# Gamma and beta of nine norms folded into weights, and one pair's pooled rows summed inside the other pair's mixture

## The chip, the cores and the metric

One Trainium2 chip, all 8 of its cores, each running the same program on its own data. The time is device microseconds of the slowest core, from the first to the last instruction with what lies around them; less is better.

## What is computed

Four sequences of 750 rows of 64 go through a tower of nine layers. Each core takes one sequence as its own (two cores share one, each for half of its output rows), but the heads of a later layer need a residual of all four, so each core computes the first layers for all four sequences, in two pairs. What matters here:

```python
h = pool(x)                        # 9 rows each weighted by a softmax of their scores, summed: 742 rows
h = h + relu_attention(norm(h))
h = h + mixture(norm(h))           # 8 routed experts of width 256, and a shared one
normed = (c - mean) / sqrt(var + 1e-5) * ln_g + ln_b        # "memory"
h = h + x + normed @ Wo + bo                                # x: the layer's input, itself a norm of h
...
for i in range(4):                 # the inner transformer
    h = layernorm(x, ln1_g[i], ln1_b[i])
    x = x + linear_attention(h @ Wq[i], h @ Wk[i], h @ Wv[i]) @ Wo[i] + bo[i]
    h = layernorm(x, ln2_g[i], ln2_b[i])
    x = x + gelu(h @ W1[i] + b1[i]) @ W2[i] + b2[i]
```

## The kernel before

Rows are tiled by 124, six tiles a sequence, twelve a pair. The program is a series of blocks (`with self.block()`); within one each engine has its own queue and they meet at semaphores, and between two blocks all engines meet at a barrier, so nothing overlaps across it. `first_sequences` runs, for pair 0 and then pair 1, `window_pool`, `relu_attention`, `first_mixture`, `memory` and `add_residuals`. `own_sequence` then does the rest for one sequence, the four `inner_layer`s late in it.

`keep(pe, us)` (L443) issues `us / 0.107` bf16 products of zeros that nobody reads; it stands wherever TensorE would sit idle. All of them are L446.

`norm` (L458) is one block: DVE takes statistics (L489, L492), ScalarE the root, DVE centres (L498) and multiplies (L504), the last two in halves of the tiles. TensorE then transposes tile by tile (L565), ScalarE and DVE copy the transposed tiles out, and products with the weights follow (`jobs`, L633). With gamma and beta DVE multiplies and adds once more over all tiles (L523, L526), and each transpose waits for all of that:

```python
last.then_inc(s["sum_even"] if scaled else s["normed"], e - a)      # L505, each half of L504
pe.wait_ge(s["normed"], nt if scaled else t + 1)                    # L562, ahead of tile t
```

`keep` ahead of the transposes is longer with them, too: 0.7 + 0.3 nt, and 0.1 nt more for each of gamma and beta. Ten executions of such a norm concern the change: one in `memory` for each pair (12 tiles, L1945) and two in each of four `inner_layer`s (6 tiles, L2540 and L2613). The transposed rows have a row of ones below, so that the weights' last row adds a bias.

`window_pool` (L1423) turns the input rows, computes scores (L1457 to L1501), takes their softmax, and in a last block sums the weighted windows. There DVE multiplies tiles 6 to 11 and then 2 to 5 by their probabilities (L1524), POOL tiles 0 and 1; TensorE sums tiles 6 to 11 (L1545) and DVE the rest with one strided reduction (L1533). `keep` of 3.4 us stands before and of 3.0 us behind TensorE's products. The pair's windows lie in one buffer, `windows`; SP asks for the second pair's rows and windows in the norm of the first pair's attention.

`gated_mixture` (L1689) runs 72 products of 372 tokens by 128 hidden values for a pair. For each n TensorE does two matmuls (L1719), ScalarE the gelu (L1775), DVE multiplies by the expert's gate (L1789), and TensorE adds the result to the output (L1737). The gate is spread over partitions by one matmul for two n (L1726). TensorE works in batches of four n: the first matmuls of a batch, then the second ones of the batch before, for which it waits until DVE has done all four. The gate matmul of a batch's second two waits for DVE's four of the batch before as well, as it has two banks. There are four banks for the gelu's input and eight buffers for its output. At n = 44 DVE copies a finished part out (L1784).

In `memory` a block (L1880) does the last products, DVE's scans and ScalarE's sines; DVE's cast L1921 needs ScalarE's last sine. In `inner_layer` norm 1 is followed by one block of linear attention (L2549) whose `keep` of 2.1 us stands before TensorE's wait for the exponentials (L2588 to L2591). A block ahead of the four layers has POOL's memsets and a `keep` of 0.9 us (L2910 to L2925).

Of the kernel before, what the change touches and what calls it, by code (L numbers as in the profile page):

```python
# [32 lines left out]
ALU = mybir.AluOpType  # L33
# [80 lines left out]

def constants():
# [31 lines left out]
def layout(i):  # L147
# [33 lines left out]
    w["h1_g"], w["h1_b"] = _rows(i["L1_attn_ln_g"]), _rows(i["L1_attn_ln_b"])  # L181
# [86 lines left out]
    for l in range(DEPTH):  # L268
        at = 0
        for a in (i["L3_attn_Wq"][l], i["L3_attn_Wv"][l], i["L3_attn_Wk"][l], aug(i["L3_attn_Wo"][l], i["L3_attn_bo"][l]),  # L270
                  aug(i["L3_attn_W1"][l], i["L3_attn_b1"][l]),
                  i["L3_attn_W2"][l].reshape(2, 128, D).transpose(1, 0, 2).reshape(128, -1), aug(np.zeros((D, D), np.float32), i["L3_attn_b2"][l]),
                  _rows(i["L3_attn_ln1_g"][l]), _rows(i["L3_attn_ln1_b"][l]), _rows(i["L3_attn_ln2_g"][l]), _rows(i["L3_attn_ln2_b"][l])):
            lw[l, :a.shape[0], at:at + a.shape[1]] = a
            at += a.shape[1]
# [13 lines left out]
        "jobs_ready", "jobs_done", "jobs_done_a", "jobs_done_d", "cuts_ready", "maxima_placed", "rows_cleared_0", "rows_cleared_1"]  # L289
# [56 lines left out]
class Tower:  # L346
# [1076 lines left out]
    def window_pool(self, b):  # L1423

        s, X9, SC = self.s, self.X9, self.ST2[:, 0:self.nt * WIN]
# [94 lines left out]
        x4 = X9.rearrange("p t (w c) -> p t w c", c=D)  # L1520
        own, shared = NT, 2
        with self.block() as block:
# [3 lines left out]
            @block.vector  # L1526
            def _(dve):
                self.wait_windows(dve, b)
                weigh(dve, own, self.nt).then_inc(s["mask_ready"], 1)
                weigh(dve, shared, own).then_inc(s["probs_ready"], 1)  # L1530
                dve.wait_ge(s["probs_ready"], 1)
                dve.wait_ge(s["centred"], 1)
                dve.tensor_reduce(self.H[:, 0:own], X9[:, 0:own].rearrange("p t (w c) -> p t c w", c=D), AX.X, ALU.add).then_inc(s["sum_ready"], 1)  # L1533
# [19 lines left out]
            @block.scalar  # L1553
            def _(act):
                act.wait_ge(s["pv_ready"], 1)
                act.activation(self.H[:, own:], self.bank(0)[0:P, 0:(self.nt - own) * D].rearrange("p (t d) -> p t d", d=D), ACT.Copy)\
                   .then_inc(s["copied_a"], 1)

# [130 lines left out]
    def gated_mixture(self, into, src, gate, hidden, hidden_bias, out_w, bias, experts, parts):  # L1689
# [21 lines left out]
        with self.block() as block:  # L1711
# [66 lines left out]
            def _(dve):  # L1778
                link = self.chain(dve, s["step_dve"])
                for n in range(N + 1):  # L1780
                    if n in ended_at and ended_at[n] % 2:
                        h = ended_at[n]
                        dve.wait_ge(s["pv_ready"], per_part * (h + 1))
                        dve.tensor_copy(self.QT[:, cols(h)], O(h)).then_inc(s["copied_d"], 1)  # L1784
                    if n == N:
                        break
                    dve.wait_ge(s["hidden_act"], n + 1)
                    dve.wait_ge(s["scores_ready"], n // 2 + 1)
                    dve.tensor_tensor(G(n), G(n), B(n // 2), ALU.mult).then_inc(s["hidden_used"], 1)  # L1789
                for a in range(0, nt, NT):  # L1790
# [4 lines left out]
    def first_mixture(self, b):  # L1795
# [12 lines left out]
                     tuple((L * q + a, n) for q in range(self.seqs) for a, n in EVEN))  # L1808
# [59 lines left out]
    def memory(self, b):  # L1868
# [10 lines left out]
        with self.block() as block:  # L1879
# [65 lines left out]
        self.norm(self.Y, self.A, self.nt, D, 1e-5, gamma=self.w("h1_g"), beta=self.w("h1_b"), turned=self.C1,  # L1945
                  jobs=[("t", self.wx("h1_o"), self.C1, self.A, None)])
# [580 lines left out]

    def load_layer(self, sp, l, i, sem):
# [3 lines left out]
    def inner_layer(self, l, i):  # L2532
# [7 lines left out]
        self.norm(self.R, self.X, NT, D, 1e-5, gamma=W[0:P, 704:768], beta=W[0:P, 768:832],  # L2540
                  loads=(lambda sp: self.load_layer(sp, l + 1, 1 - i, s["loaded"]), 16), turned=self.XT,
                  jobs=[("c", W[:, 128:192], xt, self.KT, None), ("t", W[:, 0:128], xt, self.QV, None)])
# [7 lines left out]
        with self.block() as block:  # L2550
# [26 lines left out]
            def _(act):  # L2577
# [35 lines left out]
        self.norm(self.R, self.X, NT, D, 1e-5, gamma=W[0:P, 832:896], beta=W[0:P, 896:960], turned=self.XT)  # L2613
        self.mixture(self.R, self.XT, None, 128, lambda e, c: ([W[:, 256 + 128 * c:384 + 128 * c]],), None,
# [131 lines left out]
def first_sequences(t):  # L2746
# [14 lines left out]
    t.MB = t.sb("mixture_bias_parts", [128, 2, D], F32R)  # L2761
    t.XR = t.sb("input_rows", [ROWED, t.seqs, RUN * D])
# [42 lines left out]

    for b in range(NSEQ // PAIR):
        t.window_pool(b)
        t.relu_attention(b)
        t.first_mixture(b)
        t.memory(b)  # L2810
        t.add_residuals()


def own_sequence(t, out):
# [88 lines left out]
    with ExitStack() as last:  # L2903
        t.ctx = last
        t.QV = t.sb("inner_queries_values", [P, NT, 2 * D])
        t.XS = t.sb("own_token_parts", [128, LO], F32R)
# [75 lines left out]
```

## Time and profile before

| | us |
|---|---|
| median of 3 runs | 1798.47 (1797.78 to 1808.74) |
| the profiled execution | 1797.16 |
| its span, core 3, the slowest | 1795.5 |
| spans of the eight cores | 1788.5 to 1795.5 |
| TensorE busy on core 3 | 1580.7 (88%) |
| of that `keep` (L446) | 306.3 |
| DVE, ScalarE, POOL busy | 1056.1, 761.3, 102.4 |

A row of the timeline gives start, busy time or length in us, engine, line, operation, what is written and read, how many instructions are merged in it, and in brackets the engine's idle time before it and what ended that. PEld is TensorE's weight load, PEq its queue; L431 is the barrier between blocks. A matmul of fp32 shows as two records. The granted clock is TensorE's, 1.00 for 2.4 GHz and 0.50 for 1.2.

### The profile page before, as it was taken

The numbers are of one execution on the slowest core, as the hardware profiler recorded it, in microseconds if no ns is written. First come the engines' busy times: TensorE is split into PE (matmuls) and PEld (weight loads), VectorE is DVE, ScalarE is ACT, GpSimd is POOL, SyncE is SP. The second block draws the span as 40 slices with busy tenths as digits, with TensorE's granted clock in tenths as the row PEclk, the third lists the DMA queues.
The fourth block names the chain that finished last, engine by engine and source line by source line (L and its number), as shares of the span: only waits on it lengthen the run. The fifth ranks groups of instructions, "written<-read, shape, count | busy, mean of one in ns | idle before, by whom it ended". The sixth has DMA issues, their size and how long they took to land. (4 is left out here: it accounts for less than half of the span.)

```text
span 1795.5 us, 31918 instructions; the slowest of 8 cores (1788.5 to 1795.5 us)
## 1 busy us (share of the span) xinstructions
PE 1580.7 (88%) x8813; PEld 1120.1 (62%) x8813; DVE 1056.1 (59%) x3281; ACT 761.3 (42%) x1497; POOL 102.4 (6%) x302
## 2 busy tenths in 40 slices
PE   7989998899996799978399989999998998788787
PEld 4666676576576555566266656666665666666655
DVE  5655436645346554344779768867875664444534
ACT  3236523225531254513346546655655663233232
POOL 2100010100011000000201001100100000000200
PEclk9989989999998888889799999999999999999978
DMA  6300000000002200000021110111111000100000
GB/s 165 86 1 1 1 1 1 1 1 1 1 1 84 99 1 1 1 1 1 1 53 48 48 32 22 48 49 52 48 48 35 1 1 32 35 12 12 1 1 3
DMA packets 14721, 46.48 MB, mean 26 GB/s; under 512 B 2616, under 2 KB 7480, under 8 KB 13016
## 3 DMA queue, kind: packets, MB, share of 16 engines
q1 hardware_dynamic: 14552, 44.44, 8.2%
q8 instruction: 80, 1.31, 0.3%
q14 instruction: 89, 0.73, 0.1%
HBM read 38.14 MB, written 0.10 MB: 21 GB/s over the span
## 5 line engine op out<-in xcount | busy, mean ns | idle before, releaser
L2459 PE MATMUL psum<-hidden,tables 128*128 128x372 f32 x1024 | 407.0, 481 | 1.0 <-DVE hidden L2499 1.0
L446 PE MATMUL psum<-nothing_bf,ident_bf 124*124 124x248 bf16 x2426 | 306.3, 286 | 79.3 <-PEq L431 58.6
L446 PEld LDWEIGHTS psum<-nothing_bf,ident_bf 124*124 124x124 bf16 x2426 | 281.9, 145 | 98.8 <-issue 96.3
L2499 DVE SCALAR_TENSOR_TENSOR hidden<-psum,hidden 128x372 f32<-128x372 f32 x512 | 272.1, 541 | 84.3 <-ACT hidden L2469 79.6
L2469 ACT ACTIVATE hidden<-psum 128x372 f32<-128x372 f32 x512 | 245.3, 481 | 179.2 <-PE psum L2444 164.2
L2444 PE MATMUL psum<-score_parts,pair_of_keys 128*128 128x372 f32 x512 | 312.3, 614 | 2.7 <-PEq L431 2.7
L2459 PEld LDWEIGHTS psum<-hidden,tables 128*128 128x128 f32 x1024 | 185.1, 191 | 66.2 <-issue 6.7
L2444 PEld LDWEIGHTS psum<-score_parts,pair_of_keys 128*128 128x128 f32 x512 | 98.6, 193 | 63.8 <-issue 4.5
L440 ACT ACT_TABLE_LOAD x47 | 60.3, 1283 | 112.0 <-PEq L431 111.9
L1789 DVE TENSOR_TENSOR expert_hidden<-expert_hidden,psum 128x372 f32<-128x372 f32 x144 | 71.4, 542 | 50.6 <-ACT expert_hidden L1775 50.4
L1775 ACT ACTIVATE expert_hidden<-psum,weights_sequences 128x372 f32<-128x372 f32 x144 | 72.6, 570 | 44.7 <-PE psum L1719 44.6
L806 DVE TENSOR_REDUCE neg_max_of_part<-psum 124x1 f32<-124x744 f32 (+4 forms) x66 | 42.9, 649 | 50.4 <-PE psum L730 43.7
L1719 PE MATMUL psum<-token_parts,mixture_weight_parts 128*128 128x372 f32 x288 | 70.1, 345 | 2.1 <-PEq L431 2.0
L1319 DVE TENSOR_REDUCE block_maxima<-psum 124x4 f32<-124x496 f32 x96 | 53.8, 605 | 29.5 <-PE psum L1220 20.8
L881 ACT ACTIVATE probs<-psum,neg_max_of_part 124x744 f32<-124x744 f32 (+4 forms) x66 | 43.1, 654 | 47.6 <-DVE neg_max_of_part L807 41.1
L1719 PEld LDWEIGHTS psum<-token_parts,mixture_weight_parts 128*128 128x128 f32 x288 | 48.5, 188 | 21.6 <-issue 21.6
L1737 PE MATMUL psum<-expert_hidden,weights_sequences 128*64 128x372 f32 x288 | 53.8, 490 | 0.5 <-DVE expert_hidden L1789 0.5
L873 ACT ACTIVATE probs_t_of_part<-psum 124x496 f32<-124x496 f32 (+1 forms) x66 | 32.6, 494 | 43.5 <-PE psum L741 43.5
L1217 PE MATMUL psum<-head_keys,head_queries 128*124 128x496 f32 (+3 forms) x128 | 44.9, 406 | 5.9 <-DMA head_queries<-zero_rows 3.7
L1231 PE MATMUL psum<-head_queries,head_keys 128*124 128x496 f32 x84 | 43.6, 540 | 3.1 <-DMA head_queries<-maxima_turned 1.6
L2157 POOL TENSOR_TENSOR pair_candidates<-best_of_side 124x32 f32<-124x32 f32 (+4 forms) x120 | 21.8, 215 | 413.5 <-DVE best_of_side L2122 413.5
L982 POOL TENSOR_TENSOR probs_t_of_part<-probs_t_of_part,weights_shared 124x124 f32<-124x124 f32 x48 | 23.5, 495 | 380.5 <-ACT probs_t_of_part L908 365.4
(538 smaller groups left out, 2441.1 us busy)
## 6 DMA issues: line engine op xcount, KB each, us to landing
tables<-in_tables SPq DMA_DIRECT2D x8, 2048.0 KB, 8.5
windows<-in_x SPq DMA_DIRECT2D x12, 504.0 KB
score_parts<-score_parts SPq DMA_DIRECT2D x64, 93.0 KB, 2.2
layer_weights<-in_layers SPq DMA_DIRECT2D x5, 480.0 KB, 4.2
tables<-in_pack_late SPq DMA_DIRECT2D x1, 1872.0 KB, 7.6
weights_own<-in_pack_own SPq DMA_DIRECT2D x1, 1692.0 KB, 11.1
expert_hidden<-in_mixture SPq DMA_DIRECT2D x1, 1152.0 KB, 14.5
key_head_weights<-in_head_weights SPq DMA_DIRECT2D x4, 288.0 KB, 7.7
```

What stands on the lines that cost most here:

```text
L440: act.preload_act_table(func)
L446: pe.matmul(self.bank(bank)[0:P, 0:2 * P], self.identb[:, :], self.still[:, :], start=True, stop=True)
L1217: last = pe.matmul(B[0:P, c:c + m * P], QS(n, a)[:, tile(t)], KS(n)[:, P * k:P * (k + m)], start=True, stop=not diagonal)
L1319: dve.tensor_reduce(BM(n)[:, a, 4 * h:4 * h + size[h]], B[0:P, 0:size[h] * P].rearrange("p (b c) -> p b c", c=P), AX.X, ALU.max).then_inc( ...
L1719: last = pe.matmul(U(n), wt, src[:, cols(h)], start=(k == 0), stop=(k == 1))
L1737: pe.matmul(O(h)[D * c:D * c + D], out_w(e, c), G(n), start=(e == 0 and c == 1), stop=(e == experts - 1), skip_group_check=True).then_inc( ...
L1775: act.activation(G(n), U(n), ACT.Gelu, bias=hidden_bias(e, c)).then_inc(s["hidden_act"], 1)
L1789: dve.tensor_tensor(G(n), G(n), B(n // 2), ALU.mult).then_inc(s["hidden_used"], 1)
L2444: pe.matmul(Z(n), self.PICK[:, 128 * (c % 8):128 * (c % 8) + 128], self.SPLIT[:, u, c // 8, 0:width(u)], start=True, stop=True).then_inc(s ...
L2459: pe.matmul(KV(u), self.TABLES[u // 2][:, 128 * c:128 * c + 128], PK(m), start=(c == 0), stop=(c == NC - 1)).then_inc(s["pv_ready"], 1)
L2469: act.activation(E(n), Z(n), ACT.Exp).then_inc(s["exp_ready"], 1)
L2499: dve.scalar_tensor_tensor(PK(n), Z(n), 0.0, E(n), ALU.is_gt, ALU.mult).then_inc(s["picked"], 1)
```

## The change

Two edits. The first: `_scale_and_shift` makes a 128 x 128 matrix of gamma (diagonal) and beta (a column), and one product of it with a weight matrix gives weights that act on the centred and divided rows directly. `memory`'s output weights are folded once (first pair, kept for the second), each layer's query, key, value and first mixture weights once, a layer ahead. The nine norms then have no gamma and beta.

The second: `window_pool` is split. Both blocks of sums become `window_sums`, run for pair 0 alone, with DVE's reduction replaced by four additions. The second pair's scores move to between the first pair's attention and mixture, and its weighting and sums become 28 DVE steps inside the first pair's `gated_mixture`, one behind each odd n from 3 to 57. `H` gets a second buffer, and the probabilities one of their own.

```diff
+def _scale_and_shift(g, b):
+    out = np.zeros((128, 128), np.float32)
+    out[:D, :D] = np.diag(np.asarray(g).reshape(-1))
+    out[:D, D] = np.asarray(b).reshape(-1)
+    out[D, D] = 1.0
+    return out
...
@@ window_sums (the end of window_pool before)
-                dve.tensor_reduce(self.H[:, 0:own], X9[:, 0:own].rearrange("p t (w c) -> p t c w", c=D), AX.X, ALU.add).then_inc(s["sum_ready"], 1)
+                link = self.chain(dve, s["sum_ready"])
+                for n in (4, 2, 1):
+                    link(dve.tensor_tensor(x4[:, 0:own, 0:n], x4[:, 0:own, 0:n], x4[:, 0:own, n:2 * n], ALU.add))
+                link(dve.tensor_tensor(self.H[:, 0:own], x4[:, 0:own, 0], x4[:, 0:own, 8], ALU.add))
...
+    def window_step(self, dve, k, out):
+        x4 = self.X9.rearrange("p t (w c) -> p t w c", c=D)
+        sc3 = self.SW.rearrange("p (t w) -> p t w", w=WIN)
+        first, step = 3 * (k // 7), k % 7
+        tiles = slice(first, first + 3)
+        if k == 0:
+            self.wait_windows(dve, 1)
+        elif step >= 3:
+            dve.wait_ge(self.s["windows_summed"], k)
+        if step < 3:
+            t = first + step
+            last = dve.tensor_tensor(x4[:, t], x4[:, t], sc3[:, t].unsqueeze(2).broadcast_to((P, WIN, D)), ALU.mult)
+        elif step < 6:
+            n = (4, 2, 1)[step - 3]
+            last = dve.tensor_tensor(x4[:, tiles, 0:n], x4[:, tiles, 0:n], x4[:, tiles, n:2 * n], ALU.add)
+        else:
+            last = dve.tensor_tensor(out[:, tiles], x4[:, tiles, 0], x4[:, tiles, 8], ALU.add)
+        last.then_inc(self.s["windows_summed"], 1)
...
@@ gated_mixture, behind the gate product of DVE
+                    if following is not None and n % 2 and 3 <= n < 3 + 2 * 28:
+                        self.window_step(dve, (n - 3) // 2, following)
...
@@ memory
+                if b == 0:
+                    pe.wait_ge(s["copied_a"], 4)
+                    pe.matmul(self.bank(6)[:, 0:D], self.wx("h1_a"), self.wx("h1_o"), start=True, stop=True).then_inc(s["out_done"], 1)
                 self.keep(pe, 12.6)
             @block.scalar
             def _(act):
+                if b == 0:
+                    act.wait_ge(s["out_done"], 1)
+                    act.activation(self.OF[:, :], self.bank(6)[:, 0:D], ACT.Copy).then_inc(s["out_done"], 1)
...
-        self.norm(self.Y, self.A, self.nt, D, 1e-5, gamma=self.w("h1_g"), beta=self.w("h1_b"), turned=self.C1,
-                  jobs=[("t", self.wx("h1_o"), self.C1, self.A, None)])
+        self.norm(self.Y, self.A, self.nt, D, 1e-5, turned=self.C1, jobs=[("t", self.OF[:, :], self.C1, self.A, None)])
...
+    def fold(self, pe, i):
+        W = self.LW[i]
+        pe.matmul(self.bank(6)[:, 0:192], W[:, 704:832], W[:, 0:192], start=True, stop=True)
+        pe.matmul(self.bank(6)[:, 192:448], W[:, 832:960], W[:, 256:512], start=True, stop=True).then_inc(self.s["jobs_ready"], 1)
+
+    def take_folded(self, act, i):
+        act.wait_ge(self.s["jobs_ready"], 1)
+        act.activation(self.FW[i], self.bank(6)[:, 0:448], ACT.Copy).then_inc(self.s["jobs_done"], 1)
...
@@ inner_layer
                 act.activation(C1[0:D, 0:4 * P], self.bank(3)[0:D, 0:4 * P], ACT.Copy).then_inc(s["queries_copied_act"], 1)
+                if l + 1 < DEPTH:
+                    self.take_folded(act, 1 - i)
...
-                self.keep(pe, 2.1)
+                self.keep(pe, 0.9)
+                if l + 1 < DEPTH:
+                    self.fold(pe, 1 - i)
                 pe.wait_ge(s["exp_ready"], 1)
...
-        self.norm(self.R, self.X, NT, D, 1e-5, gamma=W[0:P, 832:896], beta=W[0:P, 896:960], turned=self.XT)
+        self.norm(self.R, self.X, NT, D, 1e-5, turned=self.XT)
...
@@ first_sequences
+    t.window_scores(0)
+    t.window_sums(0)
     for b in range(NSEQ // PAIR):
-        t.window_pool(b)
         t.relu_attention(b)
+        if b == 0:
+            t.window_scores(1)
         t.first_mixture(b)
         t.memory(b)
         t.add_residuals()
+        t.H = t.H2
...
@@ own_sequence, the block ahead of the layers
             def _(pe):
+                t.fold(pe, 0)
                 t.keep(pe, 0.9)
+            @block.scalar
+            def _(act):
+                t.take_folded(act, 0)
```

## Rows read from the trace of the kernel before

**Rows 1.** The page, busy us of TensorE, share of the span, instructions

```profile
PE 1580.7 (88%) x8813; PEld 1120.1 (62%) x8813; DVE 1056.1 (59%) x3281; ACT 761.3 (42%) x1497; POOL 102.4 (6%) x302
```

**Rows 2.** Timeline and line L1524 (ns), core 3, the second pair's sums

```profile
L1524 DVE TENSOR_TENSOR windows<-windows,stat_of_part x1: 3759/3759/3759, 322.0 to 322.0; 124x3456 f32<-124x3456 f32 x1
...
321.95 8.15 DVE L1524 TENSOR_TENSOR windows<-windows,stat_of_part 124x3456 f32<-124x3456 f32 x2 [0.47 <-PEq L431]
322.36 5.33 POOL L1524 TENSOR_TENSOR windows<-windows,stat_of_part 124x1152 f32<-124x1152 f32 x1 [40.69 <-SPq L431]
...
336.94 1.62 DVE L489 BATCH_NORM_STATS2 tile_statistics_of_part<-h 124x6 f32<-124x64 f32 x12 [0.60 <-DVEq L431]
```

**Rows 3.** Timeline, core 3: a 12-tile norm without gamma, then one with it

```profile
56.87 1.03 DVE L504 TENSOR_TENSOR xn_of_part<-xn_of_part,stat_of_part 124x384 f32<-124x384 f32 x2 [0.17 <-DVE stat_of_part L501]
57.57 1.67 PE L565 MATMUL psum<-weights_first,xn_of_part 124*64 124x124 f32 x12 [0.43 <-DVE xn_of_part L504]
...
271.43 1.03 DVE L504 TENSOR_TENSOR a_of_part<-a_of_part,stat_of_part 124x384 f32<-124x384 f32 x2 [0.17 <-DVE stat_of_part L501]
272.57 0.96 DVE L523 TENSOR_TENSOR a_of_part<-a_of_part,weights_sequences 124x768 f32<-124x768 f32 x1
...
274.73 1.69 PE L565 MATMUL psum<-weights_first,a_of_part 124*64 124x124 f32 x12 [0.70 <-DVE a_of_part L526]
```

**Rows 4.** Line L523 (ns), then timeline: 6-tile norms without gamma, with it

```profile
L523 DVE TENSOR_TENSOR xn_of_part<-xn_of_part,layer_weights x8: 558/558/559, 1529.8 to 1658.7; 124x384 f32<-124x384 f32 x8
...
858.85 0.63 DVE L504 TENSOR_TENSOR xn_of_part<-xn_of_part,stat_of_part 124x192 f32<-124x192 f32 x2 [0.17 <-DVE stat_of_part L501]
...
859.36 0.90 PE L565 MATMUL psum<-weights_first,xn_of_part 124*64 124x124 f32 x6 [0.44 <-DVE xn_of_part L504]
...
1529.07 0.63 DVE L504 TENSOR_TENSOR xn_of_part<-xn_of_part,stat_of_part 124x192 f32<-124x192 f32 x2 [0.17 <-DVE stat_of_part L501]
...
1531.17 0.88 PE L565 MATMUL psum<-weights_first,xn_of_part 124*64 124x124 f32 x6 [0.87 <-DVE xn_of_part L526]
```

**Rows 5.** Timeline, core 3, `keep` in a layer's second norm

```profile
1582.54 5.32 PE L446 MATMUL psum<-nothing_bf,ident_bf 124*124 124x248 bf16 x34 [0.98 <-PEq L431]
```

**Rows 6.** Timeline, the first pair's sums: core 0, then core 3

```profile
43.60 6.07 DVE L1533 TENSOR_REDUCE h<-windows 124x384 f32<-124x3456 f32 x1 [0.17 <-DVE windows L1524]
45.06 3.13 PE L446 MATMUL psum<-nothing_bf,ident_bf 124*124 124x248 bf16 x28
...
49.30 3.13 PE L446 MATMUL psum<-nothing_bf,ident_bf 124*124 124x248 bf16 x28
```

**Rows 7.** First mixture: window (busy PE, PEld, DVE, ACT, POOL; clock; DMA), then timeline

```profile
150.00:165.00 15.00, 15.00 (x85) 9.93 (x81) 8.89 (x19) 8.36 (x17) 0.00 (x0) 1.00 0.01 2
...
134.76 1.97 DVE L1789 TENSOR_TENSOR expert_hidden<-expert_hidden,psum 128x372 f32<-128x372 f32 x4 [1.32 <-ACT expert_hidden L1775]
...
137.85 0.33 PE L1726 MATMUL psum<-gate_parts,gate_rows 128*128 128x372 f32 x1
...
141.14 0.33 PE L1726 MATMUL psum<-gate_parts,gate_rows 128*128 128x372 f32 x1
```

**Rows 8.** Timeline, core 3: a 64-column copy of ScalarE, then the first `memory`

```profile
39.71 0.24 ACT L1827 ACTIVATE mixture_bias_parts<-weights_sequences 128x64 fp32r<-128x64 f32 x1
...
216.94 1.43 ACT L1898 ACTIVATE kt_of_part<-kt_of_part 64x1488 f32<-64x1488 f32 x1
...
225.92 0.94 DVE L1921 CAST token_parts<-qt_of_part 128x1488 fp32r<-128x1488 f32 x1 [0.77 <-ACT qt_of_part L1902]
```

**Rows 9.** Timeline, core 3: the block ahead of the layers, then layers

```profile
1521.89 0.71 POOL L2925 MEMSET hidden_of_part<- 64x744 f32 x1
...
1536.40 2.19 PE L446 MATMUL psum<-nothing_bf,ident_bf 124*124 124x248 bf16 x19 [0.85 <-PEq L431]
...
1538.81 0.55 PE L2591 MATMUL psum<-weights_first,kt_of_part 64*124 64x64 f32 x6 [0.22 <-ACT kt_of_part L2580]
...
1589.33 1.49 PE L1605 MATMUL psum<-xt_of_part,layer_weights 128*128 128x372 f32 x4 [0.83 <-PEq L431]
```

More of the change, by code:

```diff
@@ L180, in layout @@
     w["h1_g2"] = aug(i["L1_attn_Wg2"], i["L1_attn_bg2"])
-    w["h1_g"], w["h1_b"] = _rows(i["L1_attn_ln_g"]), _rows(i["L1_attn_ln_b"])
+    w["h1_a"] = _scale_and_shift(i["L1_attn_ln_g"], i["L1_attn_ln_b"])
     w["h1_o"] = aug(i["L1_attn_Wo"], i["L1_attn_bo"])
@@ L272, in layout @@
                   i["L3_attn_W2"][l].reshape(2, 128, D).transpose(1, 0, 2).reshape(128, -1), aug(np.zeros((D, D), np.float32), i["L3_attn_b2"][l]),
-                  _rows(i["L3_attn_ln1_g"][l]), _rows(i["L3_attn_ln1_b"][l]), _rows(i["L3_attn_ln2_g"][l]), _rows(i["L3_attn_ln2_b"][l])):
+                  _scale_and_shift(i["L3_attn_ln1_g"][l], i["L3_attn_ln1_b"][l]), _scale_and_shift(i["L3_attn_ln2_g"][l], i["L3_attn_ln2_b"][l])):
             lw[l, :a.shape[0], at:at + a.shape[1]] = a
@@ L288 @@
         "keys_copied", "values_ready", "values_copied_a", "values_copied_d", "sides_ready", "sides_copied", "rank_steps",
-        "jobs_ready", "jobs_done", "jobs_done_a", "jobs_done_d", "cuts_ready", "maxima_placed", "rows_cleared_0", "rows_cleared_1"]
+        "jobs_ready", "jobs_done", "windows_summed", "jobs_done_a", "jobs_done_d", "cuts_ready", "maxima_placed", "rows_cleared_0", "rows_cleared_1"]
 class Semaphores:
@@ L1421, in _, with window_scores @@
                    .then_inc(s["copied_d"], 1)
-    def window_pool(self, b):
-        s, X9, SC = self.s, self.X9, self.ST2[:, 0:self.nt * WIN]
+    def window_scores(self, b):
+        s, SC = self.s, self.SW
         seqs = range(self.seqs)
@@ L1518, in window_pool, with window_sums @@
         self.softmax_block(sc3, self.nt, WIN, idle=1.2)
-        x4 = X9.rearrange("p t (w c) -> p t w c", c=D)
+    def window_sums(self, b):
+        s, x4 = self.s, self.X9.rearrange("p t (w c) -> p t w c", c=D)
+        sc3 = self.SW.rearrange("p (t w) -> p t w", w=WIN)
         own, shared = NT, 2
@@ L1557, in _ @@
                    .then_inc(s["copied_a"], 1)
+    def window_step(self, dve, k, out):
+        x4 = self.X9.rearrange("p t (w c) -> p t w c", c=D)
+        sc3 = self.SW.rearrange("p (t w) -> p t w", w=WIN)
+        first, step = 3 * (k // 7), k % 7
[13 more added lines that the diff above has]
+        last.then_inc(self.s["windows_summed"], 1)
     def relu_attention(self, b):
@@ L1687, in _, with gated_mixture @@
                                            self.bank(a // NT)[0:P, 0:n * D].rearrange("p (t d) -> p t d", d=D), ALU.add))
-    def gated_mixture(self, into, src, gate, hidden, hidden_bias, out_w, bias, experts, parts):
+    def gated_mixture(self, into, src, gate, hidden, hidden_bias, out_w, bias, experts, parts, following=None):
         s, nt = self.s, into.shape[1]
@@ L1807, in first_mixture @@
                      ([self.MB[:, x] for x in range(2)], gates), E0 + 1,
-                     tuple((L * q + a, n) for q in range(self.seqs) for a, n in EVEN))
+                     tuple((L * q + a, n) for q in range(self.seqs) for a, n in EVEN), self.H2 if b == 0 else None)
     def load_rest(self, block):
@@ L2539, in inner_layer @@
         xt = self.XT[:, 0:L]
-        self.norm(self.R, self.X, NT, D, 1e-5, gamma=W[0:P, 704:768], beta=W[0:P, 768:832],
+        F = self.FW[i]
+        self.norm(self.R, self.X, NT, D, 1e-5,
                   loads=(lambda sp: self.load_layer(sp, l + 1, 1 - i, s["loaded"]), 16), turned=self.XT,
-                  jobs=[("c", W[:, 128:192], xt, self.KT, None), ("t", W[:, 0:128], xt, self.QV, None)])
+                  jobs=[("c", F[:, 128:192], xt, self.KT, None), ("t", F[:, 0:128], xt, self.QV, None)])
         KM, KT, C1 = self.KM, self.KT[0:D, 0:L], self.C1
@@ L2612, in _ @@
                 last.then_inc(s["prod_ready"], 1)
-        self.norm(self.R, self.X, NT, D, 1e-5, gamma=W[0:P, 832:896], beta=W[0:P, 896:960], turned=self.XT)
-        self.mixture(self.R, self.XT, None, 128, lambda e, c: ([W[:, 256 + 128 * c:384 + 128 * c]],), None,
+        self.norm(self.R, self.X, NT, D, 1e-5, turned=self.XT)
+        self.mixture(self.R, self.XT, None, 128, lambda e, c: ([F[:, 192 + 128 * c:320 + 128 * c]],), None,
                      lambda e, c: W[:, 512 + D * c:576 + D * c], ([W[:, 640:704]], self.XT), 1, False, ((0, HALF), (HALF, HALF)))
@@ L2761, in first_sequences @@
     t.MB = t.sb("mixture_bias_parts", [128, 2, D], F32R)
+    t.OF = t.sb("folded_out_weights", [128, D])
+    t.H2 = t.H
+    t.H = t.sb("first_h", [P, t.nt, D])
+    t.SW = t.sb("window_probs", [P, t.nt * WIN])
     t.XR = t.sb("input_rows", [ROWED, t.seqs, RUN * D])
@@ L2905, in own_sequence @@
         t.QV = t.sb("inner_queries_values", [P, NT, 2 * D])
+        t.FW = [t.sb(f"folded_weights_{i}", [128, 448]) for i in range(2)]
         t.XS = t.sb("own_token_parts", [128, LO], F32R)
```

## The prediction

> **What bounds the kernel now.** I read the page's busy table first, then the timeline of the stretches that the change touches, then the cadence inside the first mixture. The busy table says TensorE 88% [rows 1], but that is not a bound: much of it is `keep`, bf16 products of zeros whose results nobody reads. Outside the mixtures the kernel is a string of short blocks, each a chain through DVE, ScalarE and TensorE that ends at a barrier, so what counts is the chain in each block, mostly DVE's. Inside the first mixture it is the other way round: TensorE is busy 15.00 of 15 us and DVE 8.89 [rows 7]. So two kinds of edit must be priced: instructions taken out of a chain (worth their whole length), and instructions put beside a full TensorE (worth nothing, as long as DVE stays ahead).
>
> **Part 1, nine norms (ten executions).** In a norm with gamma the two factors stand between the last multiplication (L504) and the transposes (L565), and these wait for all tiles. With 12 tiles L504 starts at 271.43 and the transposes at 274.73, 3.30 us later; in the same norm without gamma it is 57.57 - 56.87 = 0.70 [rows 3], since the transposes may then start after the first half. So 2.60 us each, 5.2 for the two pairs. With 6 tiles: 1531.17 - 1529.07 = 2.10 with, 859.36 - 858.85 = 0.51 without [rows 4], 1.59 each; two norms in each of four layers: 12.7 us. The warming matmuls in front shrink alike (11 fewer for a 6-tile norm), so they don't become the end, except where the granted clock is low: at 1582.54, after TensorE had waited for DVE at the end of a block, the 34 of them took 5.32 us, where the code counts 3.6 for them, and ended at 1587.86, behind DVE's work [rows 5]. There 23 are still late, and I take 0.4 us back from each of two norms. Sum: 5.2 + 12.7 - 0.8 = 17.1 us; the bounds are 18 (never low) and 14 (low in all eight layer norms).
>
> **Part 2, the second pair's sums.** Its block starts at 321.95 and the next one's DVE work at 336.94 [rows 2]. The block goes whole, barrier included: 15.0 us. What stands before it (turned rows, scores, softmax) only moves ahead of the first mixture, with all its instructions; ScalarE's Exp table is loaded there instead of later, and the Sqrt table now in the first mixture's norm and no longer in the second attention's, both beside DVE's statistics. SP's queue is not touched: the second pair's rows and windows are asked for at the same place, in the first attention's norm, so they have that whole attention to arrive. I cost the move at 0.
>
> **Part 3, the sums inside the first mixture.** 28 steps, one behind each second product of DVE: per 3 tiles three multiplications of 576 elements, then additions of 768, 384, 192 and 192. Prices by rows: 3456 elements of this very product took 3.76 us at full speed [rows 2], 768 took 0.96 [rows 3], 384 took 0.56 [rows 4]; that is 1.04 ns an element and about 0.16 us. Four products of 372 in a burst take 1.97 us [rows 7], 0.49 each, and start to start 0.07 less than a single one. So the steps cost 0.69, 0.89, 0.49, 0.29, 0.29; seven of them 4.0, all 28 16 us. The 56 products beside which they stand last 14 batches x 3.29 us (141.14 - 137.85) = 46.1 us on TensorE; DVE would be busy 56 x 0.49 + 16 = 43.5 of it. It fits on average, and the order inside a batch decides. The gate matmul of the next batch's second half (L1726) waits for the batch's fourth product: DVE ends it at 134.76 + 1.97 = 136.73, the matmul runs at 137.85 [rows 7]: 1.12 us to spare. The step inside a batch (0.69 or 0.89) fits. What overhangs is carried on: from a batch with 0.69 + 0.69, 1.97 + 1.38 - 3.29 = 0.06; from the worst, 0.69 + 0.89, another 0.26, in all 0.32; the next batch (0.49 + 0.29) takes it up. Only at product 44, where DVE also copies a finished part (0.55), is 1.12 exceeded, by 0.11 and then 0.06 twice. Cost: 0.3 us; bounds 0 and, by the rivals below, 11.
>
> **Part 4, the first pair's sums.** The reduction (6.07 us) becomes additions of 1536, 768, 384 and 384 elements: 1.76 + 0.96 + 0.56 + 0.56 + three gaps of 0.1 = 4.1. But TensorE's warming ends that block next: on core 0 at 45.06 + 3.13 = 48.19 against DVE's old end 43.60 + 6.07 = 49.67, so 1.5 of the 2.0 are gained; on core 3 the warming began later and ended at 49.30 + 3.13 = 52.43, and nothing is gained [rows 6]. I take 0.7.
>
> **Part 5, what is added.** In the first `memory` ScalarE now waits for a 64-column product and copies it (0.24 us [rows 8]) before Abs at 216.94. The product by columns from the layer's 744 in 1.49 us [rows 9] is 0.15, with its start and the two semaphores 0.8 in all. DVE waits for ScalarE at L1921 (0.77 us idle [rows 8]), so all of it is on the path: 0.8, between 0.5 and 1.2. In three layers the 448-column fold (by the same row 0.9 us) replaces 1.2 of the 2.2 us of warming that began at 1536.40 and ends about 1538.4, before TensorE's next instruction at 1538.81 [rows 9]; the copy stands last in ScalarE's queue, behind which only DVE's and TensorE's output steps end the block: 0, at the low clock up to 0.7 each. In the opening block the fold (1.0 us with its start) stands ahead of 0.9 us of warming, beside POOL's memset, which ends at 1522.60 [rows 9]: between 0 and 1.0, I take 0.4.
>
> **Sum.** 17.1 + 15.0 + 0.7 - 0.3 - 0.8 - 0.4 = 31.3 us. The profiled execution took 1797.2 us (span 1795.5), so 1765.9; the median of the three runs is 1.3 above it: **1767 us**.
>
> **A rule against the change.** The second product of the pair's sums, 2304 elements, took 8.15 - 3.76 = 4.4 us, 1.9 ns an element, while POOL was in its own 5.33 us product; the first was not slowed [rows 2]. I read it as a wait for POOL's end (327.7), after which 2304 elements take 2.4 us: 330.1, as seen. The Trainium skill (SBUF — State Buffer, Who interferes with whom) has it so: a DVE instruction with two SBUF inputs and a GpSimd one that reads SBUF exclude each other for a whole instruction; the trace agrees. As POOL is idle in the mixture (0 busy [rows 7]), it would leave the steps at full speed.
>
> **The rivals.**
> *DVE becomes the mixture's bound.* If a step between two products costs a full single instruction each time (0.76, 0.96, 0.56, 0.36, 0.36) and the products 0.55, DVE needs 56 x 0.55 + 18.2 = 49 us against 46.1: +3, with coupling +5: 1770 to 1772. For it: every step stands alone between semaphore waits. Against: in bursts the products, which also have two waits each, overlap by 0.07. Chance 0.13. The Trainium skill (VectorE: DVE Perf Modes, Rules for kernel authors) speaks for it: it advises fewer DVE instructions rather than fewer semaphores, as each flushes the pipe; by its (N + 151)/0.96 GHz the sum would be this rival's.
> *The strided pieces are slow.* At the reduction's 6.07 us / 3456 = 1.76 ns or the 1.9 ns above, 13,056 elements take 23 to 25 us + 28 x 0.09 instead of 16: DVE 53 to 55 us, +8 to +11 with coupling: 1775 to 1778. Against: the first product has the same layout at 1.09. Chance 0.05.
> *The clock takes some back.* The kernel loses warming matmuls and keeps its barriers. If in each of the eight layer norms and in the moved scores 1.2 GHz is granted for one stretch like [rows 5], each gives 0.5 to 1 us back: 1771 to 1775. Chance 0.14.
> *More than forecast:* the first pair's block gives 1.5 and no norm is slowed, fold hidden: 1762 to 1764. Chance 0.09, inside my range.
> *The other side:* TensorE begins to wait for DVE in each batch, and with these gaps is granted 1.2 GHz in place of 2.4 through the mixture's 46 us: +46, against 31 won, 1812 us. It decides once more than 31 us of full TensorE work run at the low level. Against: 1.00 granted and no idle time there [rows 7], and waits of 0.1 us by the working of part 3. Chance 0.02.
> *It does not do what it says:* the steps wait for windows, or the block's time returns elsewhere (15 us): 1782. The windows have a whole attention to land. Chance 0.02.
>
> **Numbers.** My forecast (1764 to 1770) has 0.55. The range takes in all but the slow strides and the last two: 1761 to 1775. A measurement here tells about 1% from no change: below 1780.5 come all but the last two, 0.96, of which I keep 0.95; these two are within 1% (1812 is 0.8% above), 0.04; slower by more, 0.01.
>
> **What would show it.** In the changed profile: L504 to L565 0.7 and 0.5 us in the ten norms; no block between the second softmax and a norm; the layers 3.2 us shorter each; the added DVE instructions at 0.7 to 1.0 us with no idle TensorE, the mixture still 3.29 us a batch; L1921's idle time 0.8 longer. Wrong would be a batch over 3.4 us, or layers with `keep` ending after DVE.

## The result, and the profile after

| | before | changed |
|---|---|---|
| median of its runs, us | 1798.47 (1797.78 to 1808.74, 3 runs) | 1779.71 (1772.57 to 1788.53, 4 runs) |
| ratio | | 0.9882, 95% interval 0.9854 to 0.9911 |
| TensorE, DVE, ScalarE, POOL busy, slowest core | 1580.7, 1056.1, 761.3, 102.4 | 1567.4, 1041.9, 762.6, 96.9 |

Now and then the cores of one die run at a lower clock and the whole takes some per cent longer (a fourth run of the kernel before took 1843.19 us); such runs are left out here and below.

Faster by 1.2% by the ratio, about 21 us (18.8 by the two medians), where 31 were forecast. 1779.7 lies 5 us above the range. The same kernel once more, in six runs, gave 1776.5, ratio 0.9858 (0.9833 to 0.9883).

The page of the changed kernel, busy us of TensorE, and two lines of its view of the cores:

```profile
PE 1567.4 (88%) x8578; PEld 1108.1 (62%) x8578; DVE 1041.9 (59%) x3289; ACT 762.6 (43%) x1501; POOL 96.9 (5%) x301
...
core 2: 1758.8 us, clock 0.947
...
core 4: 1778.3 us, clock 0.930
```

Against [rows 1] 13 us less TensorE, 14 less DVE. Cores with the same program and like data differ by 20 us, roughly in the order of their granted clock. The time is core 4's alone; the median core is at 1764.5, 27 us below the median core before (1791.4). So the forecast, made on core 3, was nearer the median core than the metric.

Timeline of core 3, the memory's output norm (12 tiles), then a layer's first and second norm (6 tiles):

```profile
292.98 1.03 DVE L513 TENSOR_TENSOR a_of_part<-a_of_part,stat_of_part 124x384 f32<-124x384 f32 x2 [0.17 <-DVE stat_of_part L510]
...
293.69 1.69 PE L574 MATMUL psum<-weights_first,a_of_part 124*64 124x124 f32 x12 [0.43 <-DVE a_of_part L513]
...
1512.60 0.63 DVE L513 TENSOR_TENSOR xn_of_part<-xn_of_part,stat_of_part 124x192 f32<-124x192 f32 x2 [0.17 <-DVE stat_of_part L510]
...
1513.11 0.91 PE L574 MATMUL psum<-weights_first,xn_of_part 124*64 124x124 f32 x6 [0.44 <-DVE xn_of_part L513]
...
1528.44 4.08 PE L455 MATMUL psum<-nothing_bf,ident_bf 124*124 124x248 bf16 x23 [0.98 <-PEq L440]
...
1530.99 0.63 DVE L513 TENSOR_TENSOR xn_of_part<-xn_of_part,stat_of_part 124x192 f32<-124x192 f32 x2 [0.17 <-DVE stat_of_part L510]
...
1532.35 0.80 PE L574 MATMUL psum<-weights_first,xn_of_part 124*64 124x124 f32 x6
```

From L513 to L574: 0.71 in the memory (3.30 in [rows 3]), 0.51 in the first norm (2.10 in [rows 4]), but 1.36 in the second: there 23 warming matmuls take 4.08 us, 0.18 each, end at about 1532.5, and the transposes come with their end. That is the case of [rows 5], now in all four layers. Warming that ends behind DVE's work is what the prediction named as a sign of being wrong.

The first mixture, core 3: a window (columns as in [rows 7]), all of TensorE's waits from 145 to 211 us, and two steps beside two products:

```profile
160.00:175.00 15.00, 15.00 (x83) 9.09 (x80) 13.56 (x27) 8.82 (x18) 0.00 (x0) 1.00 0.01 2
...
PE psum L1761 <- DVE expert_hidden L1824: 0.6, 1, 0.6
PE psum L1772 <- DVE expert_hidden L1824: 0.3, 1, 0.3
...
160.15 0.75 DVE L1586 TENSOR_TENSOR windows<-windows,window_probs 124x576 f32<-124x576 f32 x1
...
160.81 0.98 DVE L1824 TENSOR_TENSOR expert_hidden<-expert_hidden,psum 128x372 f32<-128x372 f32 x2
```

DVE is busy 13.56 of 15 us (8.89 in [rows 7]), TensorE 15.00 as before, and it waits for DVE for 0.9 us in the whole block. A step of 576 elements takes 0.75 us, the next product starts 0.66 behind it; two products take 0.98.

The fold of the memory's weights, core 3:

```profile
238.12 0.43 PE L1931 MATMUL psum<-weights_sequences 128*128 128x64 f32 x2
...
238.65 0.23 ACT L1939 ACTIVATE folded_out_weights<-psum 128x64 f32<-128x64 f32 x1 [0.52 <-PE psum L1931]
...
238.77 1.43 ACT L1941 ACTIVATE kt_of_part<-kt_of_part 64x1488 f32<-64x1488 f32 x1
```

Every block can be measured so, from one barrier to the next, in all eight cores. Mean over the eight cores of one profiled execution each, us (in brackets what of it ran at 1.2 GHz):

| | before | changed | changed, again |
|---|---|---|---|
| memory's output norms, both | 26.5 | 21.3 | 21.3 |
| layers' first norms, four | 39.6 | 33.3 | 33.3 |
| layers' second norms, four | 26.5 (6.3) | 22.8 (13.3) | 22.8 (13.3) |
| layers' attentions, four | 40.6 (0.1) | 41.3 (3.8) | 41.2 (3.7) |
| second pair's sums | 14.8 | gone | gone |
| first pair's sums | 14.9 | 13.5 | 13.5 |
| first mixture | 67.4 | 67.1 | 67.1 |
| first memory's products | 21.3 | 22.0 | 22.0 |
| all 20 blocks in which the change takes, adds or shortens work | 257.1 (9.3) | 227.1 (17.8) | 227.0 (18.3) |
| all others, whose work is the same | 1534.5 (184.8) | 1538.6 (192.9) | 1542.5 (200.7) |
| of these: second pair's causal product | 19.4 (0) | 20.9 (2.6) | 21.2 (3.4) |
| second and third block of key products | 220.6 (10.0) | 223.4 (16.2) | 223.7 (16.6) |
| norm behind the layers | 10.9 (0) | 12.6 (4.7) | 12.5 (4.1) |
| head attention | 186.8 (42.7) | 188.6 (45.8) | 189.1 (48.8) |

The edited blocks gave 30.0 us, against 31.3 forecast. The untouched ones took 4.2 and 8.0 back, while their time at 1.2 GHz grew by 8.1 and 15.9 us, twice as much. The four named in the last rows took 7.7 and 8.7; the rest of the untouched blocks got 3.6 and 0.7 shorter.

### The profile page after: what moved, and what is told of

It reads as the page before. It is cut to its first block and busy times, and to the rows that moved or that the text cites. A ratio compares the mean times of both kernels' runs of the same rounds, so it can differ in the third digit from the quotient of the medians.

```text
span 1778.3 us, 31448 instructions; the slowest of 8 cores (1758.8 to 1778.3 us)
## 1 busy us (share of the span) xinstructions
PE 1567.4 (88%) x8578; PEld 1108.1 (62%) x8578; DVE 1041.9 (59%) x3289; ACT 762.6 (43%) x1501; POOL 96.9 (5%) x301
## 5 line engine op out<-in xcount | busy, mean ns | idle before, releaser
L455 PE MATMUL psum<-nothing_bf,ident_bf 124*124 124x248 bf16 x2191 | 290.7, 294 | 73.9 <-PEq L440 53.7
L455 PEld LDWEIGHTS psum<-nothing_bf,ident_bf 124*124 124x124 bf16 x2191 | 266.4, 150 | 92.3 <-issue 89.7
```

Source lines behind the costliest of these rows:

```text
L455: pe.matmul(self.bank(bank)[0:P, 0:2 * P], self.identb[:, :], self.still[:, :], start=True, stop=True)
```

## The experiments

Two theories stood against each other at first. A: low-clock stretches in untouched blocks wander from run to run, and the change met a few more by chance. B: the change itself brings them about, in fixed places, having taken warming away.

"Median core" below is the median over a kernel's runs of the median of its eight spans, and its difference is to the kernel before on the same chip (1791.3 to 1792.5); "clock" is the mean over cores and runs (0.945 before). Each ratio is to that kernel before as well.

| kernel | median us | ratio (95%) | median core | clock |
|---|---|---|---|---|
| again | 1776.5 | 0.9858 (0.9833 to 0.9883) | -25.6 | 0.939 |
| norms_only | 1788.9 | 0.9943 (0.9920 to 0.9965) | -10.2 | 0.939 |
| sums_only | 1789.4 | 0.9944 (0.9923 to 0.9965) | -9.9 | 0.940 |
| layers_warm | 1772.4 | 0.9838 (0.9812 to 0.9864) | -28.3 | 0.944 |
| layers_end_only, one run | 1776.9 | | -26.2 | 0.941 |
| warm_more | 1769.8 | 0.9819 (0.9790 to 0.9848) | -34.1 | 0.948 |
| warm_most | 1757.2 | 0.9767 (0.9738 to 0.9795) | -41.2 | 0.954 |
| before_warm_most | 1793.9 | 0.9962 (0.9936 to 0.9988) | -6.5 | 0.951 |
| before_late_a | 1800.2 | 0.9996 (0.9978 to 1.0013) | +1.4 | 0.946 |
| before_late_b | 1800.6 | 0.9996 (0.9979 to 1.0013) | +0.6 | 0.948 |
| after_late | 1774.5 | 0.9858 (0.9831 to 0.9884) | -24.1 | 0.942 |
| steps_twice | 1782.9 | 0.9901 (0.9870 to 0.9933) | -15.3 | 0.940 |

**The changed kernel again**, no edit.

> The changed kernel once more, unaltered, in five rounds beside the kernel before. Theory A (the edits won about 31 us on each core, as the touched blocks show, and what is missing are low-clock stretches in blocks that the change doesn't touch, which fall elsewhere from run to run): the median core of a run is 24 to 31 us shorter than before in most runs, the slowest core of a run lies 4 to 15 us above its median core, and in this profile the blocks of the product keys (+3.3 us in the first profile) and of the heads move by a microsecond or more against the first profile of the same kernel. Theory B (the change itself takes warming away and so buys low-clock stretches in fixed places): the causal product of the second pair (+1.8 us), the block behind the last layer (+1.7) and the fourth layer's attention (+0.7) are as long as in the first profile, in every core. Time 1772 to 1788 us by both.

On average the causal product, the key products and the norm behind the layers are as long as in the first profile (table above): what B said. But not in each core, as B wanted: in the first profile the causal product took 21.2 us, with a stretch at the low level, on six cores, and 19.8 with none on cores 2 and 3, in the second 21.1 to 21.2 on all eight. The head attention is where cores and runs differ (184.3 to 195.7 us in the first profile), but that is a spread around nearly the same mean, 188.6 and 189.1. A falls as the explanation of most of the mean; it keeps the spread. (19.8 without a low stretch against 19.4 before: 0.4 us of the causal product's loss has another cause, which stays open.)

**Each half alone.**

```diff
 norms_only = before + _scale_and_shift, fold, take_folded, the norms without gamma and beta
 sums_only  = before + window_scores / window_sums / window_step, following=, the second H
```

> Only the folding of gamma and beta, on top of the kernel before. By the touched blocks of the first profile it is worth 5.2 (memory, twice) + 9.7 (eight layer norms) - 0.7 - 0.1 - 0.7 (folds, the last layer's shorter warming) = 13.4 us, so about 1785 against 1798.5; the prediction had 15.9. Theory B wants the block behind the last layer 1.7 us longer than before and the second pair's causal product unchanged; theory A gives neither a fixed size.

> Only the second pair's sums inside the first pair's mixture, and the four additions, on top of the kernel before. The block gone is 15.0 us, the first pair's block 1.5, the mixture costs 0: 16.5 us, so about 1782. Theory B wants the second pair's causal product at 21.2 us (19.4 before) with a low-clock stretch of 2.6 us in it, since the warming of the removed block is gone, and so 1784; theory A wants it free to be 19.4.

Both are worth 10 us, not 13.4 and 16.5. In the profiles, norms_only won 11.4 us in the blocks that it edits and lost 1.1 in the others. sums_only won 16.1 in its three (both blocks of sums and the mixture), of 16.5 expected, and lost 5.1 in all others. B in its simple form is hit too. With the norms alone the norm behind the layers takes 11.3 us, where B wanted 12.6; with the sums alone the causal product takes 20.1 and is slowed on two cores of eight, where B wanted 21.2. And with the sums alone the layers' norms are those of before, yet they get longer (the last second norm 7.2 instead of 6.4, with 4.1 us at the low level), and the norm behind the layers is at 12.4, where the same code took 10.9. Only what stands 1300 us ahead of it was changed. So neither chance nor the block's own content decides alone where the low clock falls: what the program did before, or when it gets there, does as well.

The kernel before shows the same within itself. Its first layer's second norm, core 3, beside the second layer's in [rows 5]:

```profile
1546.51 3.78 PE L446 MATMUL psum<-nothing_bf,ident_bf 124*124 124x248 bf16 x34 [0.98 <-PEq L431]
```

The same 34 matmuls stand behind the same idle time of 0.98 us and the same attention block, and take 3.78 us here and 5.32 there.

**A block more in the kernel before**, to test that with nothing taken away. It delays all that follows and also adds work for TensorE; which of the two acts is not told apart.

```diff
+        if b == 1:
+            with self.block() as block:
+                @block.tensor
+                def _(pe):
+                    self.keep(pe, 1.5)      # before_late_b: 3.2
         self.norm(self.H, self.X, ...       # the second pair's attention
```

> The kernel before with one block more, that does nothing but 1.5 us of warming matmuls, at the place where the removed block of sums stood (ahead of the second pair's attention). Computation and order are those of before. If only the content of a block decides how long it takes, every block behind it is as long as before and the time is the new block's length (about 2.5 us) more. If the position in time decides too where low-clock stretches fall, blocks far behind it change by 0.5 to 2 us each, in all cores alike (candidates: the products of the keys, 110 us each, the layers' second norms, the block behind the last layer), and the sum of that, with either sign, is as large as the missing part of the change's gain (5 us).

> The same with 3.2 us of warming matmuls instead of 1.5. By content alone: the block's length (about 4.2 us) more than before, and 1.7 more than with 1.5 us. By position: the blocks behind it change in other places than with 1.5 us, and the difference between the two kernels is not 1.7 us.

Core 3: the first row of added warming, then five microseconds in the causal product from 2 us behind its start (same columns as above); first with 1.5 us, then with 3.2:

```profile
332.37 1.66 PE L446 MATMUL psum<-nothing_bf,ident_bf 124*124 124x248 bf16 x14 [1.80 <-PEq L431]
...
352.50:357.50 5.00, 4.94 (x21) 2.87 (x22) 1.33 (x3) 0.96 (x2) 1.79 (x4) 0.66 0.00 0
```

```profile
332.89 3.25 PE L446 MATMUL psum<-nothing_bf,ident_bf 124*124 124x248 bf16 x29 [1.80 <-PEq L431]
...
354.70:359.70 5.00, 4.95 (x27) 2.95 (x28) 1.39 (x3) 0.96 (x2) 2.66 (x6) 1.00 0.00 2
```

Five microseconds from the same point of the same block: TensorE busy 4.94 and 4.95, at 0.66 and at 1.00. The longer warming alone moved the stretch out again (block 20.6 and 19.4 us, mean of eight cores). The added blocks take 2.0 and 3.5 us, and in the profiled executions the unchanged ones together got 1.8 and 3.4 us shorter (mean core 1791.7 and 1791.8 us against 1791.6). Over all runs the mean core (the mean of a run's eight spans) is 0.6 and 0.1 us above that of the kernel before, with standard errors of 0.8 and 0.7. So the 3.5 us cost next to nothing; for the 2.0 us that is likely, but less certain. The expectation by content falls.

**The same delay in the changed kernel** (3.2 us, same place).

> The changed kernel with one block more, that does nothing but 3.2 us of warming matmuls, ahead of the second pair's attention. By its content it is 3.5 us longer (that block's length in the kernel before with the same delay). The kernel before took the delay at no cost in time; if the changed kernel has more low-clock stretches to lose (219 us at the low level against 194), it takes the delay at no cost as well or gets shorter, with the second pair's causal product back from 21.2 us to 19.4; if position plays no part here, it is at 1780.

The time is again that of the kernel without the delay (1774.5 and 1776.5; mean core over all runs 1767.0 and 1767.3), with a block of 3.5 us more in it. The causal product did not go back (20.9): that part was wrong; the delay was paid for elsewhere.

**Warming in the layers.**

```diff
-                self.keep(pe, 0.9)
+                self.keep(pe, 0.9 if l + 1 < DEPTH else 2.1)      # layers_warm only
                 if l + 1 < DEPTH:
                     self.fold(pe, 1 - i)
+                    self.keep(pe, 0.4)                            # layers_warm only
 ...
                 last.then_inc(s["prod_ready"], 1)                 # the block's last product
+                self.keep(pe, 0.6)                                # both
```

> The changed kernel, with warming matmuls added where TensorE stood idle in each layer's attention block: 0.4 us behind the fold, 0.6 us behind the last product, and the last layer's first warming back at 2.1 us. If the low clock of the layers' second norms (2.5 us of warming taking 4.07 there, ahead of the transposes) comes of the idle time at the end of the block before, each of four norms gets 0.5 to 1.0 us shorter and the last layer's attention 0.7: 3 us less than the changed kernel's median core. If not, the same to 1 us more.

> The changed kernel with only the 0.6 us of warming behind the last product of each layer's attention. It tells which of the three edits of the run with warmed layers took the low-clock stretches out of the layers' second norms. If the idle time at the block's end was the cause, those norms get 4.8 to 5.1 us as there (5.5 to 5.8 without); if the change's shortened first warming (0.9 instead of 2.1 us, and in the last layer no fold) was, they stay, and the last layer's attention stays at 10.8.

layers_end_only, core 3, the end of a layer's attention and the second norm:

```profile
1521.79 0.69 PE L455 MATMUL psum<-nothing_bf,ident_bf 124*124 124x248 bf16 x5
1522.94 2.62 PE L455 MATMUL psum<-nothing_bf,ident_bf 124*124 124x248 bf16 x23 [0.45 <-PEq L440]
1525.99 0.89 PE L574 MATMUL psum<-weights_first,xn_of_part 124*64 124x124 f32 x6 [0.44 <-DVE xn_of_part L513]
```

The 23 matmuls take 2.62 us in place of 4.08, and the transposes wait for DVE again (0.44) instead of standing behind them. Five matmuls in an idle time of 1.0 us did it, though such an idle time does not bring the low clock by itself (3.78 us above). The first three norms take 4.8, 4.9 and 5.1 us (5.5, 5.8, 5.8), the last layer's attention 10.2 (10.8), only the last norm stays. So of the three edits the one at the block's end mattered, and B's shortened first warming was not the cause; this rests on one execution, in eight cores. In the profiles the edited blocks got 2.6 us (layers_warm) and 2.5 us shorter, and the median core of layers_warm is 2.7 us below the changed kernel's, as expected.

**More of it.**

```diff
 warm_more = layers_warm and
+   keep 1.0 us behind the last product of each pair's attention norm
+   keep 0.6 us at the end of the layers' mixtures and in the block behind them
-   keep(idle - 0.8) in the norms without transposes
+   keep(idle - 0.4)
 warm_most = warm_more and, at the end of each attention of the product-key stage
+   keep 2.0 us
 before_warm_most = before with the same, but for layers_warm's first two edits
```

> The changed kernel with the warming added to the layers' attention blocks (1765.3 us mean core in its profile, 1772.4 median), and more of it at the places where a low-clock stretch came behind an idle TensorE: 1.0 us at the end of the attentions' norm blocks (second pair's causal product 21.1 us against 19.4 before), 0.6 at the end of the layers' mixtures and in the short block behind them, 0.4 in the norms without transposes (the block behind the last layer's norm 12.5 against 10.9). If idle time just ahead brings the low clock, 1.7 + 1.6 + 0.6 us come back and it is at 1769; if not, it is the same as without, give or take what the position changes.

> The changed kernel with all warming added so far, and 2.0 us more of it at the end of each attention of the product-key stage, where TensorE stood idle for 3.0 us ahead of the block of key products. Those blocks take 108.3 us where no low-clock stretch falls into them and 111.5 to 112.1 where one follows that idle time (blocks of 110.0, 110.8 in the kernel before). If the idle time is what brings it, 3 + 3.5 + 1 = 7 us come off the mean core (1759.0 so far): 1752, and a median of about 1762. If not, no change.

> The kernel before with the same added warming at the same places (the changed kernel's shortened first warming in the layers isn't there to restore). If the change lost its missing 6 us to low-clock stretches, which warming now prevents in both, the two kernels with warming stand as far apart as the touched blocks say, about 31 us on the mean core; this one is then at 1783. If the missing part went elsewhere, they stand 25 us apart as before, and this one is at 1777.

The changed kernel (the run again) and then warm_most, core 3: the end of an attention, the next block's first product, and ten microseconds from 2 us ahead of that block:

```profile
1215.36 0.40 PE L779 MATMUL psum<-weights_first,out_turned 128*124 128x64 f32 x2
1218.45 1.19 PE L2144 MATMUL psum<-cut_weights,side_queries 128*124 128x256 f32 x2 [2.69 <-PEq L440]
...
1216.40:1226.40 10.00, 7.95 (x17) 5.36 (x18) 5.71 (x22) 2.84 (x7) 0.00 (x0) 0.54 0.45 106
```

```profile
1189.76 2.07 PE L455 MATMUL psum<-nothing_bf,ident_bf 124*124 124x248 bf16 x18
1192.61 0.67 PE L2155 MATMUL psum<-cut_weights,side_queries 128*124 128x256 f32 x2 [0.79 <-PEq L440]
...
1190.50:1200.50 10.00, 8.71 (x42) 6.27 (x41) 7.59 (x29) 4.77 (x11) 0.00 (x0) 1.00 0.41 96
```

With the idle time filled the clock stays at 1.00 and the second and third block of key products take 108.7 and 108.9 us (111.6 and 112.1). Median 1757.2: 19 us under the changed kernel, 42 under the one before. warm_more had brought the causal product (19.8) and the norm behind the layers (10.9) back, but put a stretch into the block behind it (12.0 instead of 11.4).

With the same warming on both, the median cores stand 34.7 us apart (-41.2 and -6.5), where without it they stand 25.6 apart. By blocks, on cores 0 to 3 of the two profiles (clock 0.952 to 0.957; cores 4 to 7 of before_warm_most were at 0.937 to 0.939): edited 257.2 and 224.2, 33.0 less; the others 1523.7 and 1525.2, 1.5 more. Without the warming, on the same cores, it was 29.9 less and 2.4 more in the first profile, 29.8 less and 8.1 more in the second. So most of what the change had lost it has when the clock is looked after. The expectation said a mean core of 1783 and 31 us apart; it is 1785, and 31.5 (the profiles) to 34.7 us (all runs) apart.

**The added steps doubled.**

```diff
         if step < 3:
+            dve.tensor_tensor(Y[...], x4[:, t], sc3[:, t]..., ALU.mult)      # the same size, into a spare buffer
             last = dve.tensor_tensor(x4[:, t], x4[:, t], sc3[:, t]..., ALU.mult)
 ... the same for the additions
 ... each step now also waits for the one before it; in the changed kernel only the additions do
```

> The changed kernel with each of the 28 added DVE steps issued twice (the extra one writes to a buffer that nobody reads there). DVE then needs 56 x 0.49 + 2 x 16.2 = 60 us for the 56 products beside which TensorE needs 46.1: DVE becomes the bound and the first mixture gets 14 us longer, 81 instead of 67.1, up to 85 by what the order inside a batch adds; with once (before the doubling) nothing showed. The rival of the other side wants TensorE, which then waits in each batch, at the 1.2 GHz level through that stretch: 46 us more. The clock in the mixture tells.

Core 3, a window inside the first mixture and TensorE's waits in it:

```profile
160.00:175.00 15.00, 13.44 (x69) 7.68 (x65) 14.68 (x30) 8.24 (x17) 0.00 (x0) 1.00 0.01 2
...
PE psum L1765 <- DVE expert_hidden L1828: 8.2, 11, 1.4
...
PE psum L1776 <- DVE expert_hidden L1828: 0.3, 1, 0.3
```

The mixture takes 77.6 us, +10.5; 14 were expected. A doubled step costs less than two: of two of 0.75 the second starts 0.67 behind the first. And the changed kernel left DVE more room than the expectation had: 1.44 of 15 us idle in the window above, some 4 of the 46 (an estimate from that window). DVE is now the bound (14.68 of 15), TensorE waits 8.2 us in eleven places at the gate matmul (L1726 before, L1765 here) and 0.3 in one other, and the clock stays at 1.00.

## Why the prediction was right and wrong

**Norms in the memory, 5.2 us:** measured 5.2, the transposes 0.71 us behind L513.

**Layer norms, 12.7 less 0.8:** the mechanism was right, one term was mis-sized. The first norms gave 6.3 us of 6.4, the second ones 3.7 instead of 6.4 less 0.8. The prediction gave the low clock two norms as in [rows 5]; all four have it, and the last layer's attention is 0.7 longer. With warming at the end of the block before (warm_more), the second norms take 4.8 to 5.2 us (6.4 to 6.9 in the kernel before), and the full 12.7 are there.

**The second pair's sums, 15.0:** 14.8. **The first pair's, 0.7:** 1.4, within its bounds 0 and 1.5. The additions' end and the warming's end were rightly set side by side, but most cores gain what core 0 was to gain, 1.5 us; core 3, for which nothing was forecast, went from 15.1 to 13.3.

**The mixture, -0.3:** no cost, it is 0.3 shorter. Start to start a step costs a little less than priced (0.66 for 0.69), and it fits as the gate matmul's slack said. The first rival, DVE as the bound, is refuted at this load and shown at twice this load, in the very wait that was named. That rival leant on a formula of the Trainium skill (VectorE: DVE Perf Modes, The TRN2 errata — SBUF-src ops pay a fixed extra latency per instruction), which for one fp32 instruction gives, as an estimate, (576 + 151) / 0.96 = 757 ns for a step and 957 for 768 elements; the trace has 0.75 and 0.95 us, it agrees. What it was used for failed, since a product starts 0.66 us behind a step that takes 0.75. The other side's rival needed TensorE at 1.2 GHz as soon as it waits in each batch: doubled steps made it wait, eleven times and up to 1.4 us, and it stayed at 1.00. The rival of slow strides falls too: a step of 576 elements takes 0.75 us, with POOL at 0.00 beside it. The windows had landed, and no block's time came back elsewhere as a whole, so the last rival did not come either.

**What is added, 0.8 and 0.4:** 0.7, and 0.2 with the block behind it.

**The step that failed** is the last one of the sum, "1797.2 us (span 1795.5), so 1765.9". It takes every block that the change leaves alone to stay as long as it was. They took 4.2 and 8.0 us more, in low-clock stretches at new places: causal product +1.4 and 1.7, key products +2.9 and 3.1, norm behind the layers +1.7 and 1.5, head attention +1.8 and 2.3. The rival "the clock takes some back" (0.14, 1771 to 1775) was the right mechanism, but looked for it in the layer norms and the moved scores alone (these got 1.1 us shorter, with 2.2 us at the low level for 5.8), and stopped 1.5 to 5 us short. The profiled execution had some more on top by its slowest core, 13.8 above the median core where before it was 4.2; over the six runs of `again` and the fourteen of the kernel before beside them that distance is 8.6 and 6.0 on average. These parts are read from one or two executions each, and do not add up exactly to the 12.7 us between 1767 and 1779.7.

**Still open:** by what a block of 2.0 to 3.5 us more is given back, all but 0.6 us or less of the mean core (give or take 1), three times out of three. In the kernel before it comes in shorter unchanged blocks; what picks them is not shown, nor whether the delay or the added work does it. Nor was it tried why the head attention, untouched, is 1.4 to 2.6 us longer in every kernel that has both edits (188.2 to 189.4 against 186.8).

## What to carry to other kernels

In a kernel of short blocks with a clock near 0.94, price an edit in its own blocks, and then give the untouched ones a range of their own: here from 3 us less to 8 us more of 1530. To learn what an edit is worth, compare blocks over all cores, and the two kernels with idle TensorE time filled in both. Where TensorE idles at the end of a block for a microsecond or more, a few matmuls of zeros there are worth a try: in the changed kernel they gave 19 us of the median (16 of the median core), more than either half of this change, but in the kernel before only 6.5 of the median core.

## Not expected of the hardware

A block of 3.5 us with nothing but warming in it, put into a kernel of 1798 us, did not change its time (0.9996, 0.9979 to 1.0013). The granted clock was 0.66 and 1.00 over five microseconds from the same point of the same block, with TensorE busy 4.9 of them. Behind the same idle time of 0.98 us the same 34 matmuls took 3.78 us in one layer and 5.32 in the next. And idle times of 1.0 us (layers) and 2.7 us (key products) stood ahead of stretches at 1.2 GHz that were gone once 0.6 and 2.0 us of them were filled.
